# Four loads moved ahead and placed in the space of their own low parts, between self-attention and cross-attention

## What was changed

The fourth chunk of `wkv` (k = 3) and context blocks 2 and 3 no longer go through `wv_f` and `ctx_f`. Each is loaded to the place of its own low part, and the subtraction there is made in place. They are issued right after `wqx`, ahead of the third chunk (k = 2), and share one semaphore, `ahead`. ScalarE and GpSimd split them in that order too: chunk 3, block 2, block 3, then chunk 2, except that GpSimd does block 3 at the head of its part for head 14. The splits of blocks 2 and 3 are gone from the stretch behind the head loop, and chunk 3 from between the two copies of head 15's product. Behind the loop ScalarE's rounding of the turned input (`norm_hi_x`) stands before `rows_root` of `keys[3]`.

```diff
@@ -189,6 +189,8 @@
         place[0] = wide
         wkv = pair("wkv", [128, KC, 2, D])
 
+        wkv_f3 = over("wkv_f3", [128, KC, 256], F32, top - KC * 1024)
+
 
         room = {
             "xa": [base, base + NA * D * 4], "mask": [base + NA * D * 4, place_f],
@@ -214,7 +216,11 @@
         assert room["wv"][0] == place_w + 2 * KC * D * 4 + 2 * XH * 64 * 4
         kT = [sbl(f"kT{i}", [128, 2, MS], F32, "mid") for i in range(6)]
         assert room["mid"][0] == place_v
-        ctx += [pairl(f"ctx{i}", [128, KC, MS], "mid") for i in (2, 3)]
+        ctx_f23 = []
+        for i in (2, 3):
+            ctx.append(pairl(f"ctx{i}", [128, KC, MS], "mid"))
+
+            ctx_f23.append(over(f"ctx_f{i}", [128, KC, MS], F32, room["mid"][0] - (4 * KC * MS + 31 & ~31)))
         assert room["mid"][0] <= place_v + NB * 256 * 4
         ee = [sbl(f"ee{i}", [MS, 4 * T], F32, "mid" if i < 6 else "z") for i in range(8)]
         qT = [sbl(f"qT{i}", [128, 2, 2, T], F32, "mid") for i in range(2)]
@@ -437,8 +443,12 @@
         diff_set, ident_set = sig("diff_set", [0]), sig("ident_set", [0])
         wqk_in = [lane(f"wqk{i}", range(i, NH, 2)) for i in range(2)]
         wv_in, wo_in = lane("wv", range(NH // 2)), lane("wo", range(NH // 2))
-        wkv_in, wqx_in, gw_in, clear = lane("wkv", range(KC)), lane("wqx", [0]), lane("gw", [0]), lane("clear", range(3))
-        ctx_in = [lane(f"ctx{i}", range(i, NB * MC, 2)) for i in range(2)]
+        wkv_in, wqx_in, gw_in, clear = lane("wkv", range(KC - 1)), lane("wqx", [0]), lane("gw", [0]), lane("clear", range(3))
+        ctx_lane = [lane(f"ctx{i}", [n for n in range(i, NB * MC, 2) if n not in (2, 3)]) for i in range(2)]
+
+        ahead_in = lane("ahead", ("wkv", 2, 3))
+        ctx_in = [ahead_in if n in (2, 3) else ctx_lane[n % 2] for n in range(NB * MC)]
+        ctx_from = [ctx_f23[n - 2] if n in (2, 3) else ctx_f[n % 2] for n in range(NB * MC)]
         row_parts = {}
         for b in range(NB):
             r, row_parts[b] = 0, []
@@ -485,10 +495,11 @@
         exped, normed, p_turned, z_hi = sig("exped", GH), sig("normed", GH), sig("p_turned", GH), sig("z_hi", GH)
         pt_dve, pt_act = sig("pt_dve", range(NH)), sig("pt_act", range(NH))
 
-        wkv_hi, wkv_lo = sig("wkv_hi", range(KC)), sig("wkv_lo", range(KC))
+
+        wkv_hi, wkv_lo = sig("wkv_hi", (0, 1, 3, 2)), sig("wkv_lo", (0, 1, 3, 2))
         wqx_hi, wqx_lo = sig("wqx_hi", range(2)), sig("wqx_lo", range(2))
         gw_hi, gw_lo = sig("gw_hi", [0]), sig("gw_lo", [0])
-        ctx_hi, ctx_lo = sig("ctx_hi", range(NB * MC)), sig("ctx_lo", range(NB * MC))
+        ctx_hi, ctx_lo = [sig(k, [2, 3, 0, 1, *range(4, NB * MC)]) for k in ("ctx_hi", "ctx_lo")]
         kb_full, summed, rooted = (sig(n, items) for n in ("kb_full", "summed", "rooted"))
         squared = sig("squared", [(it, p) for it in items for p in ("sq", "v") if it[1] != "q" or p == "sq"])
         kn_done, tx_full, q_turned = sig("kn_done", items), sig("tx_full", tx_uses), sig("q_turned", range(NU))
@@ -766,7 +777,7 @@
                 else:
                     c = ctx[(b * MC + m) % 4]
                     w.wait_ge(*ctx_lo[b * MC + m])
-                    w.wait_ge(*wkv_lo[KC - 1])
+                    w.wait_ge(*wkv_lo[2])
                     for k in range(KC):
                         i = mm3(KB[n % 2][0:MS, :], at(c, ALL, k, ALL), at(wkv, ALL, k, hf, ALL), k == 0, k == KC - 1)
                 i.then_inc(*kb_full.did((u, m)))
@@ -1220,18 +1231,19 @@
                     hi(zT[0][:, h % 2, toks(g * HT, HT)], PJ[u][:, 0:HT]).then_inc(*z_hi.did((h, g)))
 
             def wkv_hi_act(k):
-                w.wait_ge(*wkv_in[k])
+                w.wait_ge(*(ahead_in[3] if k == 3 else wkv_in[k]))
+                f = wkv_f3 if k == 3 else wv_f
                 w.wait_ge(*pj_full["p", SEVEN[-1], 3])
                 w.wait_ge(*pj_dve["p", SEVEN[-1], 3])
-                hi(wkv[0][:, k, :, :], wv_f[:, :, :].rearrange("p (a b) n -> p a (b n)", a=2)).then_inc(*wkv_hi.did(k))
+                hi(wkv[0][:, k, :, :], f[:, :, :].rearrange("p (a b) n -> p a (b n)", a=2)).then_inc(*wkv_hi.did(k))
 
             def ctx_hi_act(n):
-                w.wait_ge(*ctx_in[n % 2][n])
+                w.wait_ge(*ctx_in[n][3 if n == 2 else n])
                 if n > 3:
                     w.wait_ge(*kb_full[2 * ((n - 4) // MC) + 1, (n - 4) % MC])
                 elif n > 1:
                     w.wait_ge(*pj_full["z", NH - 3, 1])
-                hi(ctx[n % 4][0][:, :, :], ctx_f[n % 2][:, :, :]).then_inc(*ctx_hi.did(n))
+                hi(ctx[n % 4][0][:, :, :], ctx_from[n][:, :, :]).then_inc(*ctx_hi.did(n))
 
 
             def first_root(g):
@@ -1313,12 +1325,13 @@
                     z_act(h)
                     exp_act(h + 1)
                     wkv_hi_act(1)
+                    wkv_hi_act(3)
+                    ctx_hi_act(2)
+                    ctx_hi_act(3)
                     wkv_hi_act(2)
                     wo_hi_act(7)
                 else:
-                    qk_act(h + 1, (0,))
-                    wkv_hi_act(3)
-                    qk_act(h + 1, (1,))
+                    qk_act(h + 1)
                     pt_copy(h)
                     ctx_hi_act(0)
                     ctx_hi_act(1)
@@ -1538,9 +1551,8 @@
                 hi(wqx[0][:, 2 * k:2 * k + 2, :], wqx_f[:, 2 * k:2 * k + 2, :]).then_inc(*wqx_hi.did(k))
 
             w.wait_ge(*pj_full["v", NH // 2 - 1, 6])
-            w.wait_ge(*wkv_lo[KC - 1])
+            w.wait_ge(*wkv_lo[2])
             rows_square(*keys[0])
-            ctx_hi_act(2)
             rows_root(*keys[0])
             rows_square(*keys[1])
             pt_copy(NH - 1)
@@ -1550,14 +1562,13 @@
             rows_square(*keys[2])
             z_act(NH - 1)
             rows_root(*keys[2])
-            ctx_hi_act(3)
             wqx_hi_act(1)
             norm_root(2, 0, T)
             w.wait_ge(*pj_full["z", NH - 1, 1])
             w.wait_ge(*pj_dve["z", NH - 1, 1])
             rows_square(*keys[3])
+            norm_hi_x(2, 0)
             rows_root(*keys[3])
-            norm_hi_x(2, 0)
             rows_square(0, "q")
             rows_root(0, "q")
             for n in range(NK):
@@ -2317,12 +2328,13 @@
 
             def wkv_low(k):
                 w.wait_ge(*wkv_hi[k])
-                low(wkv[1][:, k, :, :], wv_f[:, :, :].rearrange("p (a b) n -> p a (b n)", a=2), wkv[0][:, k, :, :]).then_inc(
+                f = wkv_f3 if k == 3 else wv_f
+                low(wkv[1][:, k, :, :], f[:, :, :].rearrange("p (a b) n -> p a (b n)", a=2), wkv[0][:, k, :, :]).then_inc(
                     *wkv_lo.did(k))
 
             def ctx_low(n):
                 w.wait_ge(*ctx_hi[n])
-                low(ctx[n % 4][1][:, :, :], ctx_f[n % 2][:, :, :], ctx[n % 4][0][:, :, :]).then_inc(*ctx_lo.did(n))
+                low(ctx[n % 4][1][:, :, :], ctx_from[n][:, :, :], ctx[n % 4][0][:, :, :]).then_inc(*ctx_lo.did(n))
 
             def ones(i):
                 e.memset(vb[i][:, :, 16:17], 1.0).then_inc(*consts_set.did(("one", 2 * i)))
@@ -2350,7 +2362,7 @@
                     wkv_low(0)
                     wkv_low(1)
                 if h == 14:
-                    wkv_low(3)
+                    ctx_low(3)
                     w.wait_ge(*pj_full["v", NH // 2 - 1, 6])
                     e.memset(epsc[:, 0:1], 1e-6).then_inc(*consts_set.did("eps"))
                     ones(0)
@@ -2358,14 +2370,14 @@
                     ctx_low(0)
                     ctx_low(1)
                 if h == 13:
+                    wkv_low(3)
+                    ctx_low(2)
                     wkv_low(2)
                     wo_low(7)
 
-            ctx_low(2)
             w.wait_ge(*scored[NH - 1, 1])
             for i in range(2, 6):
                 ones(i)
-            ctx_low(3)
             for n in range(NK):
                 for k in ctx_step.get(n, []):
                     ctx_low(k)
@@ -2443,13 +2455,21 @@
                     e.dma_start(vv[p % 2][r:r + n, b, :], vt[z:z + n, j, :]).then_inc(*v_moved[k].did((p, i)))
 
             def wkv_load(k):
-                w.wait_ge(*(wkv_lo[k - 1] if k else wv_lo[NH // 2 - 1]))
-                e.dma_start(wv_f[:, :, :].rearrange("p a n -> p (a n)"), wkv_d[:, k * 1024:(k + 1) * 1024]).then_inc(
-                    *wkv_in.did(k))
+                if k == 3:
+                    w.wait_ge(*pj_full["p", SEVEN[-1], 3])
+                    w.wait_ge(*pj_dve["p", SEVEN[-1], 3])
+                else:
+                    w.wait_ge(*(wkv_lo[k - 1] if k else wv_lo[NH // 2 - 1]))
+                e.dma_start((wkv_f3 if k == 3 else wv_f)[:, :, :].rearrange("p a n -> p (a n)"), wkv_d[:, k * 1024:(k + 1) * 1024]).then_inc(
+                    *(ahead_in.did("wkv") if k == 3 else wkv_in.did(k)))
 
             def ctx_load(n):
-                w.wait_ge(*(ctx_lo[n - 2] if n > 1 else wo_lo[NH // 2 - 1]))
```

(14 more changed lines are left out.)

## The program it belongs to

```python
x = x + self_attention(layernorm(x), W_K, W_Q, W_V, W_O)      # 16 heads of 128, causal, 8 x 112 tokens
x = x + cross_attention(layernorm(x), ctx_2048, Wq, Wk, Wv)   # 32 heads of 16, ctx_2048 is 8 x 375 x 512
x = x + moe(layernorm(x), gate_w, expert_*, shared_*)         # 8 experts, top 2, and a shared one

# in cross_attention
q, k, v = x @ Wq.T, context @ Wk.T, context @ Wv.T            # split into 32 heads
q, k = rmsnorm(q), rmsnorm(k)
out = softmax(q @ k.T / 4) @ v
```

## Baseline

| what | value |
|---|---|
| time, median of 3 | 911.31 us (911.27 to 911.62) |
| time of the profiled execution | 911.09 us |
| its span | 909.3 us |
| TensorE (PE) busy | 895.1 us, 98% of the span |
| VectorE (DVE) busy | 599.9 us, 66% |
| ScalarE (ACT) busy | 466.3 us, 51% |
| GpSimd (POOL) busy | 203.2 us, 22% |
| DMA | 100.88 MB, mean 111 GB/s |
| chain that ended last | PE 91%, DVE 6%, ACT 1%, issue 1% |
| granted TensorE clock | 0.998 of full speed |

### Profiler output for the unedited kernel

One profiled execution on the slowest core, in us unless ns is written; L12 is line 12 of the kernel. 1 busy time (PEld: TensorE's weight loads), 2 busy tenths in 40 slices (PEclk: granted clock), 3 DMA queues, 4 the chain that ended last, 5 costly groups with the idle time before them and its releaser, 6 DMA issues.

```text
span 909.3 us, 17950 instructions
## 1 busy us (share of the span) xinstructions
PE 895.1 (98%) x7106; PEld 781.2 (86%) x7106; DVE 599.9 (66%) x1307; ACT 466.3 (51%) x1119; POOL 203.2 (22%) x147
## 2 busy tenths in 40 slices
PE   9999999999999999999999999999999999999995
PEld 8998989898989898777877787778788888999994
DVE  7886575757575636865655655646458868888883
ACT  5533334333333344547666656666574335656651
POOL 0143232333333234301101101011000810122222
PEclk9999999999999999999999999999999999999999
DMA  6221232323212115140201001000032785989983
GB/s 222 65 93 41 93 123 94 122 93 122 96 50 99 36 47 179 35 129 29 66 2 36 25 13 36 13 24 13 7 123 76 255 262 211 375 277 299 308 201 47
DMA packets 40178, 100.88 MB, mean 111 GB/s; under 512 B 7984, under 2 KB 18336, under 8 KB 38176
## 3 DMA queue, kind: packets, MB, share of 16 engines
q1 hardware_dynamic: 35792, 90.56, 29.5%
q0 software_dynamic: 4304, 9.19, 5.0%
HBM read 73.74 MB, written 16.81 MB: 100 GB/s over the span
## 4 chain that ended last, share of the span: by engine, by line
PE 91%; DVE 6%; ACT 1%; issue 1%; POOL 0%; DVEq 0%; POOLq 0%; ACTq 0%
PE bank L576 23%; PE bank L577 22%; PE bank L578 22%; PE bank L833 5%; PE bank L850 5%; PE bank L676 3%; PE bank L652 3%; PE bank L664 1%; PE bank L692 1%; PE bank L793 1%; PE bank L959 1%; PE bank L860 1%; PE bank L967 1%; PE bank L800 1%; PE bank L705 1%
## 5 line engine op out<-in xcount | busy, mean ns | idle before, releaser
L1356 ACT ACTIVATE ee<-bank 125x448 f32<-125x448 f32 x192 | 91.2, 549 | 28.3 <-PE bank L833 28.3
L1606 DVE TENSOR_TENSOR E_lo<-F,E_hi 128x940 fp32r<-128x940 f32 (+3 forms) x62 | 80.7, 1321 | 3.1 <-ACT E_hi L1125 2.4
L576 PE MATMUL bank<-wkv_hi,ctx_hi 128*125 128x512 f32 x192 | 80.1, 417 | 0.9 <-DVE kn L1883 0.9
L2300 POOL TENSOR_TENSOR ctx_lo<-ctx_f,ctx_hi 128x500 fp32r<-128x500 f32 x24 | 30.4, 1269 | 216.9 <-ACT ctx_hi L1125 216.9
L577 PE MATMUL bank<-wkv_hi,ctx_lo 128*125 128x512 f32 x192 | 76.2, 397 | 0.0
L578 PE MATMUL bank<-wkv_lo,ctx_hi 128*125 128x512 f32 x192 | 75.7, 394 | 0.0
L1125 ACT ACTIVATE E_hi<-F 128x940 fp32r<-128x940 f32 (+3 forms) x62 | 67.7, 1139 | 8.4 <-PE bank L578 5.0
L2300 POOL TENSOR_TENSOR wqk_lo<-wqk_f,wqk_hi 128x1024 fp32r<-128x1024 f32 x14 | 35.1, 2507 | 155.6 <-ACT wqk_hi L1125 155.6
L2409 POOL DMA_INDIRECT out<-yg,meta x21 | 37.1, 1765 | 134.3 <-DMA out<-yg,meta 84.4
L1892 DVE COPY kT<-bank 128x250 f32<-128x250 f32 x48 | 20.1, 418 | 68.1 <-PE bank L793 67.8
L576 PE MATMUL bank<-wv_hi,xT_hi 128*128 128x256 f32 x224 | 63.5, 283 | 0.1
(11 more groups left out here) (409 smaller groups left out, 2584.9 us busy)
## 6 DMA issues: line engine op xcount, KB each, us to landing
F<-wexp SPq DMA_DIRECT2D x14, 1408.0 KB
F<-wexp SPq DMA_DIRECT2D x14, 768.0 KB
wqk_f<-wqk SPq DMA_DIRECT2D x16, 512.0 KB, 4.4
ctx_f<-ctx SPq DMA_DIRECT2D x24, 250.0 KB, 2.6
slots<-zt SPq DMA_DIRECT2D x3, 1799.0 KB, 8.2
xg<-slots SPq DMA_DIRECT2D x21, 256.0 KB, 7.5
wv_f<-wv SPq DMA_DIRECT2D x8, 512.0 KB, 5.6
wo_f<-wo SPq DMA_DIRECT2D x8, 512.0 KB, 3.4
```

What stands on the lines that cost most here:

```text
L576: e.matmul(out, a[0], b[0], start=first, stop=False)
L1356: e.activation(ee[(4 * n + r) % 8][:, :], SX[r][0:MS, 0:4 * T], ACT.Exp, scale=0.25).then_inc(*x_exped.did((n, r)))
L1606: return e.tensor_tensor(out, src, high.bitcast(F32), ALU.subtract)
L2300: return e.tensor_tensor(out, src, high.bitcast(F32), ALU.subtract)
```

## A guess before measuring

TensorE, at full clock, was taken to bound the kernel, idle only some 1.7 us between 360 and 390 us. Gains of 0.86, 0.60 and 0.05 to 0.1 make 1.5 us: 909.8 us, range 909.2 to 910.9.

## Timing with the edit

The edit hardly moved the run time (-0.17%).

| | before | changed |
|---|---|---|
| time, median of 16 runs | 911.30 us (910.77 to 911.83) | 909.65 us (909.12 to 910.71) |
| ratio, changed to before | | 0.9983, 95% interval 0.9976 to 0.9990 |
| profiled execution, its span | 911.09 us, 909.3 us | 909.81 us, 908.0 us |

The change makes the kernel 1.65 us faster, 0.17%; the interval goes from 0.9 to 2.2 us.

The account below looks back on a forecast made before the run.

Parts of the forecast that it names:

- the two gains: TensorE's waits for the first keys (0.86 us) and for the turned input's low part (0.60 us) both go.
- The first keys: TensorE's 0.86 us wait for the first block's normalised keys goes; keys come about 1 us earlier with block 2 split early.
- ScalarE's rounding of block 2: Block 2's high part ahead of the keys' root, 0.62 us on ScalarE, goes, helping the keys come about 1 us earlier.
- The turned input: TensorE's 0.60 us wait for its low part goes: ScalarE starts 0.7 us earlier, and VectorE's 1.07 us hold-up at 380 goes.
- The third wait: TensorE's wait of 0.23 us for the low part of z stays.
- The late copy of head 15's product: It adds 0.05 to 0.1 us to the gain.
- The failed step: GpSimd starts context block 0's low part no later than 364.92 us, so TensorE's product at 366.21 holds.
- the third weights would land later: 1 MB more traffic ahead of them, partly in DMA idle time at 348 to 350 us, delays them perhaps 1 us.
- The strongest way to slower: At 186 GB/s third weights land over 5 us later; TensorE stalls 3.7 us at 366; 913.5 us. Slower by over 0.2%: 0.08.

## Looking back

### Why the prediction came out right, and where one of its steps failed

The forecast was 909.8 us, and 909.65 was measured. The direction and the two gains were right. One step was wrong, and it took back 0.9 us of these gains.

The main cause of the gain is that two waits of TensorE closed, for the first normalised keys and for the low part of the turned input. Between the starts of the same matmuls in the profiles they were worth 1.10 and 0.72 us. Half of that was lost to a new wait: TensorE reached the first product of context and weights 0.91 us later. The net at the last matmul is 0.95 us in one pair of profiles and 1.07 in the other; the median says 1.65 us, with an interval of 0.9 to 2.2.

**The first keys, forecast 0.86 us: right in mechanism, and more in size.** The forecast said that GpSimd's low part of context block 2 held up a small operation of VectorE, 1.08 us instead of 0.17. With the change it took 0.17 us and the wait was gone. With that one GpSimd operation put back beside it, and all else as changed, one of VectorE's small operations took 1.11 us, ended with GpSimd's, and TensorE waited 1.03 us again. The page "SBUF — State Buffer" of the Trainium skill, section "Who interferes with whom", says that GpSimd shares one pair of ports with VectorE as an exclusive lock held for a whole instruction. It names VectorE operations with two inputs in SBUF as blocked by a GpSimd operation that reads SBUF. The trace agrees: the operation stuck is of that kind and was done at 372.77 us, GpSimd's at 372.74, while copies out of PSUM took 0.62 us beside GpSimd as without it. The idle time of 0.86 us understated the gain, since the starts moved by 1.10.

The forecast also counted ScalarE's rounding of block 2 (0.62 us) as a part of the keys' delay. That was wrong: with the rounding early and only GpSimd's operation late, VectorE began on the keys' root just 0.05 us earlier than before, and the keys came as late. An operation of its own, of head 15's softmax, kept VectorE busy until about then in any case.

**The turned input, forecast 0.60 us: right, 0.72 by starts.** Two causes were named, ScalarE's order and VectorE being held up at 380 us. With the order changed alone in the kernel before, the gain at that wait was 0.56 us; with everything but the order, 0.16 us. The order is most of it. The third wait, 0.23 us at 379 us, stayed as forecast.

**The late copy of head 15's product, forecast 0.05 to 0.1 us: not seen in this pair.** From 340 us to the matmuls of probabilities and values of head 14 (z of head 14, at 364 us) TensorE's steps are the same to 0.01 us before and changed. The second profile of the kernel before lost 0.09 us there; none of the other seven did.

**The failed step: that block 0's low part would start no later than before.** The forecast saw that the third weights would land later, perhaps 1 us; ScalarE began to round them 0.86 us later in one profile of the changed kernel and 0.23 in the other, measured from the same matmul. It then reckoned that GpSimd had time to spare, as the fourth weights' 2.4 us no longer stood ahead of block 0. But it looked at GpSimd's last stretch alone. Block 0 is loaded into the place of the output weights, so its load waits for their low part, and that waits behind the third weights'. Ahead of those the change put the low part of block 2, 1.66 us. The load was issued at 361.99 us instead of 359.98, the low part started at 365.36 instead of 364.92 (2.48 and 0.91 us later, as this profile ran 0.47 us ahead), and TensorE waited 0.84 us. With only that low part of block 2 moved behind those two, the load went out at 359.96 us, TensorE's wait there was gone, and the kernel took 909.04 us. The later landing by itself does not open the wait: in the changed kernel the third weights lay rounded at 355.12 us and GpSimd came to them only at 356.85, and in its second profile, where they were rounded as early as in the version with block 2 moved behind, TensorE still waited 0.69 us.

The forecast also took TensorE's product at 366.21 us as free of waits, since none was listed. It was not: in three versions where block 0's low part came earlier (ScalarE's order swapped alone, and block 2's low part moved to either later place) it started 0.16 us sooner. A product that starts 0.05 us behind the end of its input, as it did here, has no slack.

**The strongest way to slower** was this same chain, through the DMA: 1 MB at 186 GB/s delaying the third weights by over 5 us, with a stall of 3.7 us. From the third weights' low part on the chain was right. Its first link, the DMA, was far too large, and what held up that low part was GpSimd. From 348 to 352 us the queues moved 306 to 351 GB/s, and the first half of that had been idle before (4 GB/s); the stall was 0.84 us.

Sum by what was measured: -1.10, -0.72 and +0.91 make -0.91 us, where the forecast had -1.5. That the forecast time lies 0.15 us from the median owes something to luck. The profiles account for about 1 us of the 1.65; the rest is within the interval and was not traced, so its cause stays open.

### What to carry to other kernels

When work is moved ahead on an engine, follow each operation that it is now put in front of to what that one releases: here a 1.66 us subtraction, moved to where GpSimd was thought to have time, delayed a load two steps later and took back 0.9 of 1.8 us. A small VectorE operation on the critical path that takes six times its usual time is a sign of a GpSimd operation beside it; here it was 0.91 us too long, and moving GpSimd's operation away gained TensorE 1.10. A start a few hundredths of a microsecond behind its input's end can be a wait, even where the list of waits has none.

### What the runs showed of the hardware

A small VectorE operation can be passed over while GpSimd goes on without a gap. It is the scaling of the row maxima, 112x4 in SBUF, 0.17 us when nothing is beside it. In the kernel before it began beside the first of two back-to-back splits of 1.25 us and was done when that one ended, after 1.12 us, and in the changed kernel after 0.65. Where it began just as the first split ended, it waited for the second too: 1.22 us with block 2's low part put back beside the keys' root, and 2.35 us in the one profile of the version with block 2 last, through the second split and eight memsets, done only when GpSimd stopped.

The first microseconds spread. In eight profiles of six kernels, all alike up to 320 us, the same matmul (the first of z of head 14) starts between 363.81 and 364.61 us. That is a spread of 0.8 us, nearly as large as the 0.95 us that the profiles hold of the effect studied, so differences below it are to be read between two matmuls of one profile, not between spans.
